# Routed expert tiles of 128 tokens in place of 256 in a mixture-of-experts kernel

### What does this kernel compute?

```python
logits = x_flat @ gate_w.T
scores = softmax(logits)
_, topk_ids = top_k(scores, 2)
w = scores * one_hot(topk_ids, 8).sum(axis=1)
gu = einsum('nh,eih->nei', x_flat, experts_gate_up)
g, u = gu[..., :352], gu[..., 352:]
h = silu(g) * u
expert_out = einsum('nei,ehi->neh', h, experts_down)
out = einsum('neh,ne->nh', expert_out, w)
shared = silu(x_flat @ shared_gate_w.T) * (x_flat @ shared_up_w.T) @ shared_down_w.T
out = out + sigmoid(x_flat @ shared_expert_gate_w.T) * shared
return x + out
```

### Which lines change?

Routed jobs are 128 tokens wide, and there are 71 of them; shared jobs stay at 256. All operations of a routed job are narrowed to 128 columns, its down product runs for one half of 128 tokens, and input load, result copy and store are of 128 rows. The router rounds each expert's count up to tiles of 128. Buffers keep their width, except the result's, which is halved. The core of the diff:

```diff
-        y_dr = dram("y_dr", [39 * 256, D])
+        y_dr = dram("y_dr", [71 * 128, D])
...
             JT = 256
-            NJ = (2 * B * S + NE * (JT - 1)) // JT
+            RT = 128
+            NJ = (2 * B * S + NE * (RT - 1)) // RT
...
+            def width(n):
+                return RT if jobs[n][0] == "routed" else JT
...
-                        sp.dma_start_transpose(xt, xs_t[c]).then_inc(in_loaded[n % 3], 16)
+                        sp.dma_start_transpose(xt[:, :, 0:RT], xs_t[c]).then_inc(in_loaded[n % 3], 16)
...
-                        sp.dma_start(y_t[j], t["y"][j % 2][:, :, :]).then_inc(y_stored[j % 2], 16)
+                        sp.dma_start(y_t[j], t["y"][j % 2][:, :]).then_inc(y_stored[j % 2], 16)
...
-                                    ins = nc.tensor.matmul(dst[0:m], t[w][pw][:, bass.ds(e * GATE + kt * FI + lo, m)],
-                                                           t["xt"][n % 3][:, px, kt, :],
+                                    ins = nc.tensor.matmul(dst[0:m, 0:width(n)],
+                                                           t[w][pw][:, bass.ds(e * GATE + kt * FI + lo, m)],
+                                                           t["xt"][n % 3][:, px, kt, 0:width(n)],
                                                            start=(kt == 0 and k == 0), stop=(kt == KT - 1 and k == 2))
...
-                    for i in range(2):
+                    for i in range(width(n) // P):
                         for f, (lo, m) in enumerate(FTS):
                             for k, (ph, pw) in enumerate(SPLIT):
                                 ins = nc.tensor.matmul(psum[:, 6, i * D:(i + 1) * D],
...
-                    nc.scalar.activation(s[:, 0:2, :].rearrange("p f n -> p (f n)"), psum[:, b0, :], ACT.Silu,
+                    nc.scalar.activation(s[:, 0:2, 0:m], psum[:, b0, :].rearrange("p (f n) -> p f n", f=2)[:, :, 0:m], ACT.Silu,
                                          scale=1.0 / W_UP).then_inc(silu_done, 1)
...
-                    nc.scalar.copy(hi[:, 0:2, :], h[:, 0:2, :]).then_inc(h_hi, 1)
+                    nc.scalar.copy(hi[:, 0:2, 0:m], h[:, 0:2, 0:m]).then_inc(h_hi, 1)
...
-                        ins = nc.vector.tensor_copy(t["y"][c % 2][:, :, :].rearrange("p a d -> p (a d)"), psum[:, 6, :])
+                        ins = nc.vector.tensor_copy(t["y"][c % 2][:, :], psum[:, 6, 0:D])
```

More of the change, by code:

```diff
@@ L1542, in alloc @@
                                for i in range(2)]
-                    t["y"] = [sb(f"job_y{i}", [P, 2, D], stack=inner) for i in range(2)]
+                    t["y"] = [sb(f"job_y{i}", [P, D], stack=inner) for i in range(2)]
                     t["yg"] = [sb(f"job_yg{i}", [P, 2, 2, D], stack=inner) for i in range(2)]
@@ L1580, in sync @@
                                  ).then_inc(raw_loaded[e % 2], 16)
-                xs_t = xs_dr.rearrange("(j p) d -> j p d", p=JT)
-                y_t = y_dr.rearrange("(j a p) d -> j p a d", p=P, a=2)
+                xs_t = xs_dr.rearrange("(j p) d -> j p d", p=RT)
+                y_t = y_dr.rearrange("(j p) d -> j p d", p=RT)
                 out_t = tokens(out)
@@ L1658, in low_parts @@
                 def low_parts(n):
+                    m = width(n)
                     for f, rows in ((slice(0, 2), P), (slice(2, 3), FI - 2 * P)):
                         pool.wait_ge(h_hi, 2 * n + (1 if rows == P else 2))
-                        nc.gpsimd.tensor_tensor(t["hs"][n % 2][LO][0:rows, f, :], t["h"][n % 2][0:rows, f, :],
-                                                t["hs"][n % 2][HI][0:rows, f, :], ALU.subtract).then_inc(h_lo, 1)
+                        nc.gpsimd.tensor_tensor(t["hs"][n % 2][LO][0:rows, f, 0:m], t["h"][n % 2][0:rows, f, 0:m],
+                                                t["hs"][n % 2][HI][0:rows, f, 0:m], ALU.subtract).then_inc(h_lo, 1)
                 for n, (kind, half, c) in enumerate(jobs):
@@ L1806, in scalar @@
                         act.wait_ge(dn_ps, n - 1)
-                    nc.scalar.copy(hi[:, 0:2, :], h[:, 0:2, :]).then_inc(h_hi, 1)
+                    nc.scalar.copy(hi[:, 0:2, 0:m], h[:, 0:2, 0:m]).then_inc(h_hi, 1)
                     act.wait_ge(gu_ps, 2 * n + 2)
-                    nc.scalar.activation(s[0:rows, 2, :], g[2][0:rows], ACT.Silu, scale=1.0 / W_UP).then_inc(silu_done, 1)
+                    nc.scalar.activation(s[0:rows, 2, 0:m], g[2][0:rows, 0:m], ACT.Silu, scale=1.0 / W_UP).then_inc(silu_done, 1)
                     act.wait_ge(h_done, 2 * n + 2)
-                    nc.scalar.copy(hi[0:rows, 2, :], h[0:rows, 2, :]).then_inc(h_hi, 1)
+                    nc.scalar.copy(hi[0:rows, 2, 0:m], h[0:rows, 2, 0:m]).then_inc(h_hi, 1)
             def vector(dve, t):
@@ L1895, in vector @@
                 dve.wait_ge(place_ps, 1)
-                small(nc.vector.tensor_scalar(t["count"][:, :], psum[:, 5, NT * NE:(NT + 1) * NE], (JT - 1) / 2.0, 1.0 / JT,
+                small(nc.vector.tensor_scalar(t["count"][:, :], psum[:, 5, NT * NE:(NT + 1) * NE], (RT - 1) / 2.0, 1.0 / RT,
                                               ALU.add, ALU.mult))
@@ L1903, in vector @@
                 small(nc.vector.scalar_tensor_tensor(t["pos"][:, :, :], t["base"][:, :].unsqueeze(1).broadcast_to((P, NT, NE)),
-                                                     float(JT), psum[:, 5, 0:NT * NE].rearrange("p (t e) -> p t e", t=NT),
+                                                     float(RT), psum[:, 5, 0:NT * NE].rearrange("p (t e) -> p t e", t=NT),
                                                      ALU.mult, ALU.add))
@@ L1924, in gated @@
                         dve.wait_ge(h_lo, 2 * n - 2)
-                    nc.vector.scalar_tensor_tensor(h[:, 0:2, :].rearrange("p f n -> p (f n)"), psum[:, b0 + 1, :], 1.0 / W_UP,
-                                                   s[:, 0:2, :].rearrange("p f n -> p (f n)"), ALU.mult, ALU.mult
+                    m = width(n)
+                    nc.vector.scalar_tensor_tensor(h[:, 0:2, 0:m],
+                                                   psum[:, b0 + 1, :].rearrange("p (f n) -> p f n", f=2)[:, :, 0:m], 1.0 / W_UP,
+                                                   s[:, 0:2, 0:m], ALU.mult, ALU.mult
                                                    ).then_inc(h_done, 1)
                     dve.wait_ge(silu_done, 2 * n + 2)
-                    nc.vector.scalar_tensor_tensor(h[0:rows, 2, :], u[2][0:rows], 1.0 / W_UP, s[0:rows, 2, :],
+                    nc.vector.scalar_tensor_tensor(h[0:rows, 2, 0:m], u[2][0:rows, 0:m], 1.0 / W_UP, s[0:rows, 2, 0:m],
                                                    ALU.mult, ALU.mult).then_inc(h_done, 1)
```

### Where does the old version spend its time?

One profiled execution on the slowest core, in us unless ns is written; L12 is line 12 of the kernel. 1 busy time (PEld: TensorE's weight loads), 2 busy tenths in 40 slices (PEclk: granted clock), 3 DMA queues, 4 the chain that ended last, 5 costly groups with the idle time before them and its releaser, 6 DMA issues.

```text
span 2837.4 us, 70509 instructions
## 1 busy us (share of the span) xinstructions
PE 2184.9 (77%) x25511; PEld 1673.8 (59%) x25511; DVE 1751.5 (62%) x4006; ACT 1483.0 (52%) x3860; POOL 1420.0 (50%) x1371
## 2 busy tenths in 40 slices
PE   0759999999999762698677585776767567899996
PEld 0438888888888631343236443554555466699985
DVE  5636767777777617647777656888778553233344
ACT  1437777777878511006764345888888332233331
POOL 2319889888989454000070003556556325733367
PEclk9889999999999965799798887999999668999998
DMA  5340121111112154000000253222222323333345
GB/s 149 118 141 22 28 46 26 31 42 31 41 28 44 43 159 144 0 0 0 0 0 0 71 153 73 43 30 38 37 30 38 89 87 90 101 87 91 90 103 150
DMA packets 331523, 177.06 MB, mean 62 GB/s; under 512 B 176364, under 2 KB 326662, under 8 KB 331014
## 3 DMA queue, kind: packets, MB, share of 16 engines
q1 hardware_dynamic: 325126, 156.71, 23.0%
q0 software_dynamic: 6144, 16.79, 2.0%
HBM read 88.07 MB, written 66.62 MB: 55 GB/s over the span
## 4 chain that ended last, share of the span: by engine, by line
POOL 34%; PE 32%; issue 19%; DVE 7%; ACT 3%; SPq 2%; DMA 2%; DVEq 1%; POOLq 1%; ACTq 0%
POOL q_blocks L643 10%; POOL q_blocks_rel L648 8%; POOL weights L655 7%; PE psum L1750 6%; PE psum L1160 4%; PE psum L249 3%; PE psum L1762 3%; PE psum L1216 2%; POOL xs_dr L1644 2%; POOL job_yg L1653 2%; POOL ff_a L1134 2%; POOL xh L1661 2%; PE psum L761 2%; PE psum L731 2%; PE psum L720 1%
## 5 line engine op out<-in xcount | busy, mean ns | idle before, releaser
L643 POOL TENSOR_TENSOR q_blocks<-q_b,block 128x256 f16<-128x256 f16 x512 | 385.3, 777 | 180.4 <-DMA q_by_i<-q_dr 106.7
L839 ACT ACTIVATE weights_t<-psum 128x512 f16<-128x512 f32 x512 | 279.2, 594 | 231.3 <-PE psum L731 230.7
L731 PE MATMUL psum<-ident,weights 128*128 128x128 f32 x2048 | 291.8, 288 | 136.9 <-POOL weights L655 130.6
L904 DVE SCALAR_TENSOR_TENSOR weights_t<-psum,weights_t 128x512 f16<-128x512 f32 x512 | 328.0, 681 | 41.1 <-ACT weights_t L839 40.5
L731 PEld LDWEIGHTS psum<-ident,weights 128*128 128x128 f32 x2048 | 230.8, 146 | 196.2 <-DVE weights_t L904 141.2
L655 POOL TENSOR_TENSOR weights<-weights,recip 128x1024 f32<-128x1024 f32 x128 | 242.2, 1892 | 198.4 <-DVE recip L899 198.4
L648 POOL TENSOR_TENSOR q_blocks_rel<-q_by_i,block 128x512 f16<-128x512 f16 x256 | 300.4, 1173 | 0.0
L823 ACT ACTIVATE weights<-masked_scores,negmax 128x256 f32<-128x256 f32 x512 | 253.1, 502 | 19.7 <-DVE negmax L894 19.6
L881 DVE TENSOR_REDUCE negmax<-psum 128x4 f32<-128x1024 f32 x128 | 156.8, 1225 | 158.1 <-PE psum L720 158.1
L823 ACT ACTIVATE weights<-psum,negmax 128x256 f32<-128x256 f32 x512 | 236.4, 489 | 10.8 <-DVE negmax L881 10.8
L710 PE MATMUL psum<-pos_k_skewed,q_blocks_rel 128*128 128x256 f16 x1536 | 191.8, 275 | 40.5 <-POOL q_blocks_rel L648 40.5
(11 more groups left out here) (275 smaller groups left out, 4307.7 us busy)
## 6 DMA issues: line engine op xcount, KB each, us to landing
xs_dr<-zeros SPq DMA_DIRECT2D x6, 1664.0 KB, 14.9
y_dr<-job_y SPq DMA_DIRECT2D x39, 256.0 KB, 2.5
cin<-in_ctx SPq DMA_DIRECT2D x18, 512.0 KB, 3.8
v_b<-v_dr SPq DMA_DIRECT2D x36, 256.0 KB, 3.1
v_dr<-vo SPq DMA_DIRECT2D x16, 512.0 KB, 2.9
k_dr<-k_part SPq DMA_DIRECT2D x64, 128.0 KB, 1.9
q_b<-q_dr SPq DMA_DIRECT2D x108, 64.0 KB, 3.5
k_b<-k_dr SPq DMA_DIRECT2D x108, 64.0 KB, 3.6
```

The source lines that it names most:

```text
L643: nc.gpsimd.tensor_tensor(out_, src.unsqueeze(2).broadcast_to((P, GC, 8, IN)), block[:, :].unsqueeze(1).unsqueeze(3).broadcast_to((P, GC, ...
L731: ins = nc.tensor.transpose(psum[:, 4 + kt, g * P:(g + 1) * P], t["w"][n % NW][:, g, kt * P:(kt + 1) * P], ident[:, :])
L839: nc.scalar.mul(t["wt"][n % 2][HI][:, kt, :], psum[:, 4 + kt, :], A_UP).then_inc(wt_hi, 1)
L904: nc.vector.scalar_tensor_tensor(t["wt"][n % 2][LO][:, kt, :], psum[:, 4 + kt, :], A_UP, t["wt"][n % 2][HI][:, kt, :], ALU.mult, ALU.subtr ...
```

### What were the times without the change?

| | before |
|---|---|
| median of 3 runs | 2840.11 us (2838.23 to 2841.51) |
| profiled execution: its own time / its span | 2839.11 us / 2837.4 us |
| PE busy | 2184.9 us (77%) |
| PEld busy | 1673.8 us (59%) |
| DVE, ACT, POOL busy | 1751.5, 1483.0, 1420.0 us |
| matmuls of gate and up, line 1750 | 2556 |
| matmuls of down, line 1762 | 1278 |

### What happened to the run time?

Change in run time: +3.2%.

The changed kernel takes 2932.39 us (median; 2928.92 to 2937.84), the kernel before 2840.81 us in the same comparison: a ratio of 1.0324 with a 95% interval of 1.0304 to 1.0344. It is 92 us slower.

What follows compares the result with a forecast made beforehand. PE's matmuls were taken to bound the routed jobs: 39 x 5.90 = 230 us become 71 x 3.01, 214 us, removing 17 us; against that, 0.5 us for the router and 3 us for sequencing. Forecast 2827 us, range 2818 to 2850.

Steps and rivals of the forecast that it cites:

- PE's matmuls bound a routed job: Routed jobs before the change: 54 matmuls of 256 columns at 109 ns take 5.90 us a job, 230 us for 39.
- The price of a narrow matmul, 56 ns: Read from the first attention: 24 matmuls of 128 columns, each loading its own weights, take 1.35 us, 56 ns each.
- the job of 3.01 us: Routed job after the change: 36 matmuls at 0.056 us plus 9 at 0.109 us; 71 jobs take 214 us.
- the gain that it would bring: Routed jobs fall from 230 to 214 us, removing 17 us, with 9088 routed columns in place of 9984.
- the chain from the silu through ACT, DVE and POOL: Silu to low parts: 3.89 us before, expected near 2.8 us after, hidden under about 3.7 us of other matmuls.
- the input loads: Loads for routed jobs: halve in size at nearly double the rate and should stay hidden.
- "0.58 us" of sequencer work: PE's sequencer, gate and up of each job: 18 register operations of 32 ns, hidden before, harder to hide under 3.0 us.
- 3 us of the whole stage: Allowance in the forecast for per-job work on PE's sequencer that need not shrink.
- the way to a slower kernel: Sequencing, register load and waits show at 0.4 us a job, 28 us over 71, about 2852 us; slower overall: chance 0.20.
- The 0.5 us allowed for the router's longer lists: Router: its lists get longer with the change, an estimated 0.5 us.

### Why was the prediction wrong?

The main cause: each routed job keeps the same work on PE's sequencer however many tokens it has, and at 128 tokens that work is longer than the matmuls it used to run under. The prediction said 2827 us, in a range of 2818 to 2850; the measured time is 2932.39 us. With the expert numbers fixed at build time, so that no register is loaded and no address worked out, the narrow tiles took 2822.76 us, and a job fell from 4.58 to 3.00 us. That is 110 us of the kernel, more than the whole loss of 92.

Point by point:

- That PE's matmuls bound a routed job was right before (5.90 us, no gain from fixed expert numbers: a ratio of 1.0009, 0.9995 to 1.0024) and did not hold after.
- The price of a narrow matmul, 56 ns, read from the attention stage, was right: without register work 36 of them took 2.01 us. So was the job of 3.01 us (3.00 measured) and the gain that it would bring: 71 x 3.00 is 213 us against 230, and that kernel is 0.6% faster than before (ratio 0.9942, 0.9922 to 0.9962).
- That the chain from the silu through ACT, DVE and POOL and the input loads stay hidden was right: in the changed kernel the low parts are done 2.9 us before they are read (2.6 us after the silu starts, where about 2.8 were expected), and with fixed numbers jobs of 3.00 us run without a wait for a load.
- The step that failed is "0.58 us" of sequencer work for gate and up, "hidden under 5.90 us now and harder to hide under 3.0", for which 3 us of the whole stage were allowed. The cost exposed is 4.58 - 3.00 = 1.58 us a job, 112 us over 71 jobs. The mechanism was named, and even as the way to a slower kernel, but at 0.4 us a job it was sized at a quarter, and the 2852 us that this gave lay just outside the stated range.
- The 0.5 us allowed for the router's longer lists was not measured by itself in any run; nothing above hangs on it.

How it was mis-sized: the 18 plain operations were priced at their listed 32 ns, and the 6 fused ones, the 6 of the down product and the load were left out of the sum. In the changed kernel's trace the 24 operations of gate and up start over 3.0 us, 0.13 us apart with the matmuls passed on between them, so they are the length of gate and up (2.98 and 3.15 us in two jobs), not a part of it. The Trainium skill, in "Perfetto Trace Analysis", section "Sequencer-only Instruction (DRAIN, etc)", says that the profiler reports only the execution of such an instruction, not its fetch, decode or waits; this trace fits that, with 32 and 46 ns listed against 0.13 us from one to the next.

Where the 1.58 us lie: with one register load for all jobs and the addresses still worked out in each, the kernel took 2893.00 us and a job 3.98 us, so the address operations alone cost 1.0 us. Putting the load back brings the other 0.6 us. The load by itself is free: with all 71 loads and fixed addresses a job took 2.99 us (kernel 2817.22 us). It is hidden only when the sequencer gets to it early enough: where it was free it started 1.4 to 1.9 us before the first matmul of its job, and in the changed kernel, after 3.0 us of address operations, 0.9 us before, which the load and the operations behind it use up. With half of the address operations left out and the load kept, a job took 3.00 us and the kernel 2827.78 us: the loss sets in past a threshold and is no fixed price per operation. All of these runs fit one account: a job costs the longer of PE's matmuls and the sequencer's stream. Of these, the first fell from 5.90 to 3.00 us, the second did not fall with the tokens, and 71 jobs pay it where 39 did not.

The Trainium skill, in "TensorE: Matmul & The Clock Gate", section "Back-to-back issue gap", gives about 81 ns for a sustained pair of weight load and 128-column matmul. By this figure of the Trainium skill a job would be an estimated 36 x 0.081 + 0.98 = 3.9 us; the run with fixed numbers shows 56 ns and 3.00 us, so the measurement decides against it here.

What stays open: why an address operation takes some 0.13 us from start to start, more than its execution, was not taken apart. The fetching of instructions by DMA does not look like the reason: from 2500 to 2680 us the two instruction queues moved 0.35 MB in the changed kernel, and 0.48 MB in the faster kernel with half of the address operations. Four of the kernels were run once and carry no interval: the load kept but unused, one load for all jobs, one load with the addresses worked out afresh, and half of the addresses. What the first and the last two are used for, the length of a job, is read from their traces.

### What carries over to other kernels?

Before a tile is made smaller, list what each tile costs whatever its size, the register loads and address operations of the issuing sequencer among it, and compare it with the engine time that hides it now and will hide it after. Price sequencer operations by the distance between their starts in a stretch where they set the pace, not by their listed duration; and where PE idles on "issue", or matmuls of one size run slower than elsewhere at the same clock, look there first. Here the narrow tiles took 2827.78 us in one run, some 0.5% less than the kernel before (2842.34 us beside it), with half as many addresses worked out in each job (the low parts of the weights then always came from expert 0).

### What did the runs show of the hardware that had not been expected?

The register load of some 0.3 us and the operations behind it cost nothing where the load starts 1.4 us or more before the first matmul of its job (job 2.99 and 3.00 us), and the same load costs 0.6 us a job where it starts 0.9 us before (job 4.58 against 3.98 us). Twelve address operations among 36 matmuls of 128 columns, with 3 more in the down product, cost nothing (job 3.00 us); 24 and 6 cost 1.0 us (job 3.98 us).
